# A relative-attention layer with FP4 feed-forward: the first unit's loads in another order, token copies on another engine

**Trace summary.** How to read it: one execution, slowest core, us unless ns; L and a number is a source line. 1 busy time by engine, 2 the same in 40 slices (tenths; PEclk the granted TensorE clock), 3 DMA queues, 4 the chain that set the end, 5 groups by cost and what they waited for, 6 DMA issues and landing times. The chain is left out here.

```text
span 923.4 us, 52048 instructions
## 1 busy us (share of the span) xinstructions
PE 848.0 (92%) x22945; PEld 636.0 (69%) x22945; DVE 739.3 (80%) x1128; ACT 718.4 (78%) x1446; POOL 458.3 (50%) x692
## 2 busy tenths in 40 slices
PE   4667999999999999999999999999999999999833
PEld 2424888788887675677887775777877766777613
DVE  4449989898988986888988976888988967888276
ACT  3524888888888887888888888888888878888621
POOL 3461983121213755895423637994234747983111
PEclk9767999999999999999999999999999999999965
DMA  9831222122121121111221111111121111110000
GB/s 240 255 100 36 57 56 56 54 56 55 56 57 55 55 56 30 54 55 45 59 68 50 48 51 49 41 50 56 56 66 56 55 46 40 54 49 12 15 0 12
DMA packets 39138, 54.51 MB, mean 59 GB/s; under 512 B 8952, under 2 KB 30520, under 8 KB 38712
## 3 DMA queue, kind: packets, MB, share of 16 engines
q1 hardware_dynamic: 35856, 48.86, 18.5%
q10 hardware_dynamic: 3056, 2.32, 1.0%
HBM read 45.12 MB, written 5.77 MB: 55 GB/s over the span
## 5 line engine op out<-in xcount | busy, mean ns | idle before, releaser
L961 ACT ACTIVATE et<-banks 128x512 f32<-128x512 f32 x1024 | 595.8, 600 | 71.2 <-PE banks L776 20.7
L776 PE MATMUL banks<-qst,kst 98*32 98x288 bf16 (+15 forms) x5056 | 426.2, 341 | 1.0 <-ACT et L961 0.7
L1109 DVE CUSTOM_DVE_ANT_0 masked_scores<-banks,strip 128x1024 bf16<-128x1024 f32 x272 | 332.5, 1223 | 70.1 <-PE banks L725 56.9
L815 PE MATMUL banks<-et,vst 128*32 128x128 f32 x8704 | 349.2, 272 | 0.5 <-POOL et L1356 0.5
L1114 DVE TENSOR_REDUCE mx<-banks 128x1 f32<-128x1024 f32 x240 | 293.7, 1224 | 50.0 <-PE banks L719 25.4
L815 PEld LDWEIGHTS banks<-et,vst 128*32 128x32 f32 x8704 | 257.8, 110 | 45.2 <-issue 2.3
L776 PEld LDWEIGHTS banks<-qst,kst 98*32 98x32 bf16 x5056 | 163.1, 96 | 61.6 <-ACT et L961 16.5
L1356 POOL TENSOR_TENSOR et<-ex,own_sb 128x512 f32<-128x512 f32 x64 | 81.9, 1280 | 247.8 <-ACT ex L956 236.6
L719 PE MATMUL banks<-kst,qst 96*32 96x512 bf16 (+13 forms) x2560 | 190.6, 340 | 14.7 <-DVE mx L1109 7.7
L725 PE MATMUL banks<-kst,qst 96*32 96x512 bf16 (+11 forms) x2496 | 195.5, 348 | 3.3 <-DVE mx L1114 2.9
L719 PEld LDWEIGHTS banks<-kst,qst 96*32 96x32 bf16 x2560 | 76.8, 97 | 43.0 <-DVE mx L1109 15.1
(11 more groups left out here) (176 smaller groups left out, 850.6 us busy)
## 6 DMA issues: line engine op xcount, KB each, us to landing
kst<-parts_k SPq DMA_DIRECT2D x128, 96.0 KB
kst<-parts_k SPq DMA_DIRECT2D x128, 64.0 KB
qst<-parts_q SPq DMA_DIRECT2D x128, 48.0 KB
kst<-parts_k SPq DMA_DIRECT2D x128, 32.0 KB
qst<-parts_q SPq DMA_DIRECT2D x128, 32.0 KB
parts_q<-prt SPq DMA_DIRECT2D x21, 128.0 KB, 4.4
turn_sb<-turn SPq DMA_DIRECT2D x8, 256.0 KB, 7.2
qst<-parts_q SPq DMA_DIRECT2D x128, 16.0 KB
```

Source lines behind the costliest of these rows:

```text
L776: ins = pe.matmul(o[32 * g:32 * g + 32, c], kst[0:STACK_ROWS, r, v, j], qst[0:STACK_ROWS, r, v, c], start=(c.start == 0), stop=(c.stop == ...
L815: ins = pe.matmul(pv_bank[32 * x:32 * x + 32, out_cols], vst[:, u % 3, jb, :], et[:, g, 128 * x:128 * x + 128], start=(p == 0), stop=(p == T),
L961: act.activation(et[:, n % ETS, :], piece(m), ACT.Exp, scale=SCALE).then_inc(piece_taken, 1)
L1109: dve.tensor_tensor_reduce(out=masked_scores[:, e % SLOTS, :], in0=slot(e), in1=strip[:, at:at + 1024], scale=1.0, scalar=-3.0e38, op0=ALU ...
```

**Starting point.**

| | before |
|---|---|
| median of 3 runs | 927.3 us (927.04 to 927.47) |
| profiled execution, its own time | 925.17 us |
| its span in the trace | 923.4 us |
| TensorE busy | 848.0 us (92%) |
| VectorE busy | 739.3 us (80%) |
| ScalarE busy | 718.4 us (78%) |
| GpSimd busy | 458.3 us (50%) |
| mean granted TensorE clock | 0.955 of full |

**Computes.**

```python
Q, K, V = heads(x @ Wq), heads(x @ Wk), heads(x @ Wv)
term1 = einsum('bhqd,bhkd->bhqk', Q, K)
term2 = einsum('bhqd,kd->bhqk', Q, r)          # r: sines and cosines of distance
term3 = einsum('hd,bhkd->bhk', u, K)[:, :, None, :]
term4 = einsum('hd,kd->hk', v, r)[None, :, None, :]
scores = (term1 + term3 + _rel_shift(term2 + term4)) / sqrt(dk)
x = layernorm(x + einsum('bhqk,bhkd->bqhd', softmax(scores), V) @ Wo + bo)
gate, y = fp4_linear(x, w_gate), fp4_linear(x, w_up)
x = layernorm(x + fp4_linear(silu(gate) * y, w_down))
```

**Change tried.** The stack load is cut in two. Unit 0's keys are loaded as soon as the last key parts are stored, ahead of the last queries' stores on SyncE's queue; its queries are loaded from ScalarE's queue. The fixed rows of each stack (`key_stack`) are loaded between the chunks, and count on that stack's semaphore; the turn table has three buffers, and its loads no longer stand behind the fixed rows. x by token (`xb`) is loaded after chunk 1, and the feed-forward weights in unit 0 of the second block, their split into size and sign in unit 1. VectorE copies tiles 1, 3, 5 and the ten from 6 on; ScalarE keeps 0, 2 and 4. The passes of GpSimd and VectorE over all 16 token tiles (`natq` plus u, `zprod`, the sum `z`, `xb` plus bias) are cut into four quarters, three of them in later units (the bias pass in units 2, 6, 10 and 14).

```diff
@@ -102,15 +102,20 @@
     return ap.rearrange("p (n o) -> p n o", o=1).to_broadcast([shape[0], shape[1], n])
 
 
-def load_stack(sp, part_k, part_q, u, qst, kst, loaded):
-
-    r, h, q0 = u % STACKS, u % H, QB * (u // H)
+def load_keys(sp, part_k, u, kst, loaded):
+
+    r, h = u % STACKS, u % H
     rows = slice(h * DK, h * DK + DK)
     for first, p, n in K_RUNS:
         at = first * DK
         for v in range(2):
             src = part_k[p, rows, :].unsqueeze(0).to_broadcast([n, DK, S])
             sp.dma_start(kst[at:at + n * DK, r, v, :], src).then_inc(loaded, 16)
+
+
+def load_queries(sp, part_q, u, qst, loaded):
+
+    r, h, q0 = u % STACKS, u % H, QB * (u // H)
     for kind in (QU, RA):
         for first, n in Q_RUNS:
             at = (TYPE_ROWS if kind == RA else 0) + first * DK
@@ -118,6 +123,16 @@
             one = part_q[kind, h, 0, :, q0:q0 + QB]
             src = bass.AP(tensor=one.tensor, offset=one.offset, ap=[[S + 1, n * DK], [ahead, 2], [1, QB]])
             sp.dma_start(qst[at:at + n * DK, r, :, :], src).then_inc(loaded, 16)
+
+
+def load_stack(sp, part_k, part_q, u, qst, kst, loaded):
+    load_keys(sp, part_k, u, kst, loaded)
+    load_queries(sp, part_q, u, qst, loaded)
+
+
+def load_fixed(sp, a, r, kst, loaded):
+
+    sp.dma_start(kst[TYPE_ROWS:STACK_ROWS, r, :, :], a["key_stack"]).then_inc(loaded, 16)
 
 
 def program(nc, a, out):
...
@@ -179,7 +193,7 @@
             wqs = sbp("wqs", [128, C], F32)
             wk = sbp("wk", [128, C], F32)
             bias = sbp("bias", [128, 3], F32)
-            turn = sbp("turn_sb", [128, 2, 2, 512], F32)
+            turn = sbp("turn_sb", [128, 3, 2, 512], F32)
             val = sbp("val", [128, 3, 2, 512], F32)
             w1 = sbp("w1", [128, 2 * C], F32)
             w2 = sbp("w2", [128, 2 * C], F32)
@@ -199,39 +213,44 @@
                         for n in range(2):
                             src = a["turn"][n, :, 512 * c:512 * c + 512].rearrange("(o d) s -> o d s", o=1) \
                                 .to_broadcast([H, DK, 512])
-                            sp.dma_start(turn[:, c % 2, n, :], src).then_inc(in_turn[c], 16)
+                            sp.dma_start(turn[:, c % 3, n, :], src).then_inc(in_turn[c], 16)
 
                     for c in range(4):
                         end = 512 * c + 512 + (c == 3)
                         sp.dma_start(xT[:, 512 * c:end], a["xT"][:, 512 * c:end]).then_inc(in_x[c], 16)
                         if c < 2:
                             load_turn(c)
-                    for r in range(STACKS):
-                        sp.dma_start(kst[TYPE_ROWS:STACK_ROWS, r, :, :], a["key_stack"]).then_inc(fixed_in, 16)
+                    load_turn(2)
+                    sp.wait_ge(turned, 2)
+                    load_turn(3)
+                    load_fixed(sp, a, 0, kst, stack_in[0])
 
                     for c in range(4):
+                        at = slice(512 * c, 512 * c + 512)
+                        sp.wait_ge(lo_done[KK], c + 1)
+                        sp.dma_start(part_k[:, :, at].rearrange("k p s -> p k s"), prt[:, KK, :, at]) \
+                            .then_inc(parts_out[KK], 16)
+                        if c == 3:
+                            sp.wait_ge(parts_out[KK], 64)
+                            load_keys(sp, part_k, 0, kst, stack_in[0])
+                        for n in (QU, RA):
+                            sp.wait_ge(lo_done[n], c + 1 + (n == RA))
+                            c1 = S + (n == RA) if c == 3 else 512 * c + 512
+                            for p in range(3):
+                                sp.dma_start(part_q[n, :, p, :, 512 * c:c1], prt[:, n, p, 512 * c:c1]) \
+                                    .then_inc(parts_out[n], 16)
                         if c < 2:
-                            sp.wait_ge(turned, 2 * c + 2)
-                            load_turn(c + 2)
-                        for n in (KK, QU, RA):
-                            at = slice(512 * c, 512 * c + 512 + (c == 3 and n == RA))
-                            sp.wait_ge(lo_done[n], c + 1 + (n == RA))
-                            if n == KK:
-                                sp.dma_start(part_k[:, :, at].rearrange("k p s -> p k s"),
-                                             prt[:, n, :, at]).then_inc(parts_out[n], 16)
-                                continue
-                            for p in range(3):
-                                sp.dma_start(part_q[n, :, p, :, at], prt[:, n, p, at]).then_inc(parts_out[n], 16)
-                    for n in (KK, QU, RA):
-                        sp.wait_ge(parts_out[n], 64 if n == KK else 192)
-                    load_stack(sp, part_k, part_q, 0, qst, kst, stack_in[0])
+                            for r in range(c + 1, 2 * c + 2):
+                                load_fixed(sp, a, r, kst, stack_in[r])
+                    sp.wait_ge(parts_out[QU], 192)
+                    sp.wait_ge(parts_out[RA], 192)
 
                 @block.tensor
                 def _(pe):
                     def by_token(t):
 
                         if t >= 2:
-                            pe.wait_ge(nat_taken, t - 1)
+                            pe.wait_ge(nat_taken[t % 2], t // 2)
                         both = banks[:, 6 + t % 2, :].rearrange("p (k n c) -> p k n c", k=2, n=2)
                         pe.matmul(both[:, :, 0, :], xT[:, 128 * t:128 * t + 128],
                                   w1[:].rearrange("p (k c) -> p k c", k=2), start=True, stop=True)
@@ -269,15 +288,12 @@
                     act.dma_start(no_next[:], a["no_next"]).then_inc(in_rest, 16)
                     act.dma_start(urow[:], a["L0_attn_u"].rearrange("(o h) d -> o (h d)", o=1)
                                   .to_broadcast([128, C])).then_inc(in_rest, 16)
-                    act.dma_start(xb[:], a["L0_attn_x"].rearrange("b (t p) c -> p (b t) c", p=128)) \
-                        .then_inc(xb_in, 16)
-                    act.dma_start(borow[:], a["L0_attn_bo"].rearrange("(o c) -> o c", o=1)
-                                  .to_broadcast([128, C])).then_inc(xb_in, 16)
+
                     def by_token(t):
                         act.wait_ge(nat_done, t + 1)
-                        act.copy(natq[:, t, :, :].rearrange("p n c -> p (n c)"), banks[:, 6 + t % 2, 0:256])
-                        act.copy(natv[:, t, :, :].rearrange("p n c -> p (n c)"), banks[:, 6 + t % 2, 256:512]) \
-                            .then_inc(nat_taken, 1)
+                        act.copy(natq[:, t, :, :].rearrange("p n c -> p (n c)"), banks[:, 6, 0:256])
+                        act.copy(natv[:, t, :, :].rearrange("p n c -> p (n c)"), banks[:, 6, 256:512]) \
+                            .then_inc(nat_taken[0], 1)
 
                     for c in range(4):
                         at = slice(512 * c, 512 * c + 512)
@@ -293,12 +309,24 @@
                             act.copy(prt[:, n, 1, at], res[:, n, :]).then_inc(mid_done[n], 1)
                         if c >= 1:
                             by_token(2 * c - 2)
-                            by_token(2 * c - 1)
-                    for t in range(6, T):
-                        by_token(t)
+                        if c == 1:
+                            act.dma_start(xb[:], a["L0_attn_x"].rearrange("b (t p) c -> p (b t) c", p=128)) \
+                                .then_inc(xb_in, 16)
+                            act.dma_start(borow[:], a["L0_attn_bo"].rearrange("(o c) -> o c", o=1)
+                                          .to_broadcast([128, C])).then_inc(xb_in, 16)
+
+                    act.wait_ge(parts_out[QU], 144)
+                    act.wait_ge(parts_out[RA], 144)
+                    load_queries(act, part_q, 0, qst, stack_in[0])
 
                 @block.vector
                 def _(dve):
+                    def by_token(t):
+                        dve.wait_ge(nat_done, t + 1)
+                        dve.tensor_copy(natq[:, t, :, :].rearrange("p n c -> p (n c)"), banks[:, 6 + t % 2, 0:256])
+                        dve.tensor_copy(natv[:, t, :, :].rearrange("p n c -> p (n c)"), banks[:, 6 + t % 2, 256:512]) \
+                            .then_inc(nat_taken[t % 2], 1)
+
                     dve.memset(prt[:, RA, :, S:S + 1], 0.0).then_inc(lo_done[RA], 1)
                     dve.wait_ge(in_w, 64)
                     for c in range(4):
@@ -307,9 +335,9 @@
                         dve.wait_ge(proj_done, 3 * c + 2)
                         dve.tensor_scalar(val[:, QU, c % 2, :], q, bias[:, 0:1], None, ALU.add).then_inc(whole[QU], 1)
                         dve.wait_ge(in_turn[c], 32)
-                        dve.scalar_tensor_tensor(term[:, 0, :], q, bias[:, 1:2], turn[:, c % 2, 0, :],
+                        dve.scalar_tensor_tensor(term[:, 0, :], q, bias[:, 1:2], turn[:, c % 3, 0, :],
...
@@ -323,6 +351,10 @@
                         dve.wait_ge(mid_done[RA], c + 1)
                         dve.tensor_tensor(prt[:, RA, 2, at], res[:, RA, :], prt[:, RA, 1, at],
```

(108 more changed lines are left out.)

**Predicted.** The prediction took the first 85 us, a chain where TensorE waits, as the place to gain, TensorE being busy afterwards. 7 + 1.7 - 0.5, about 8 us off 927.3, gave 919 us, between 914 and 924.

**After the run.** The edit hardly moved the run time (+0.32%).

The change made the kernel slower: 929.43 us (928.16 to 931.73, median of 12 runs) beside 927.02 us before in the same comparison, a ratio of 1.0032 [1.0023, 1.0041] (taken over all runs, so it isn't the quotient of the two medians). That is 0.3%, small but clear of the noise. The forecast was 919 us, at most 924.

What follows compares the result with a forecast made beforehand.

Steps and rivals of the forecast that it cites:

- the first matmul 7 us earlier: Start of the second block: first score matmul near 50.7 us instead of 57.76, 7 us earlier, through earlier keys and queries.
- 1 us of hand-over: Between the token tiles' end and the first score matmul: about 1 us left, with keys and queries landed before.
- the chunks 2.5 us earlier: First block: less waiting for the turn table, some 1.5 us back for VectorE's copies; last token copy follows, 2.5 us earlier.
- The wait of 3.82 us for the turn table: Third chunk of the first block: a third buffer and loads no longer ahead of the table should remove most of it.
- Unit 0's gain: Unit 0, bound by VectorE: the sum over all tokens took 2.28 us, only a quarter stays there, 1.7 us less.
- What is given back: Later units: the other quarters of the sum and most of GpSimd's token passes move there, costing 0.5 us.
- one way to end slower: Steady units: some 11 us of GpSimd's passes delay its masked pieces, TensorE waits for all; about 930 us, slower 0.04.

**Why the prediction was wrong.**

**The main cause.** The kernel became 2.4 us slower because of the new order on SyncE's queue: the six loads of unit 0's keys were put ahead of the last six query stores. The first block can't end before these stores have landed. SyncE first waited 6.1 us for the key store to land, then spent 3.8 us on the key loads, so the query stores were issued from 49.1 to 52.9 us, 8.3 us later than before (40.8 to 44.5). The last token copy ended at 51.9 us, but the second block began only at 57.1, beside 53.0 before. With the key loads put back behind the stores, and all else of the change kept, the second block began at 49.5 us and the kernel took 921.75 us, 0.5% less than before the change and 7.7 us less than with it. About 5 us of that are the block's end, which came 0.3 us after the last token copy instead of 5.2; the rest is in the last paragraph of this part.

**The step that failed: the first matmul 7 us earlier.** The forecast counted the keys and queries of unit 0 to land early, and 1 us of hand-over from the last token copy to the first score matmul. It looked at what the first matmul waited for, not at what the first block's end waits for. The operands did come early enough: the first matmul no longer waited for them but for the block's end, with TensorE idle for 6.03 us, and came at 57.12 us, 0.6 us earlier than before. The forecast also took the keys to be loaded right after their own store; that store landed 6.5 us after its issue, 2.5 before. Nor did the other order give the 7 us: with the key loads behind the stores the block ended early, but the matmul then waited for its keys until 52.98 us, 4.8 us earlier than before the change.

**The step ahead of it, the chunks 2.5 us earlier, failed too, at little cost.** The wait of 3.82 us for the turn table went. In its place ScalarE stood 3.81 us while it issued the bias row's load behind that of x, moved to that point by the change; the last key store gained 0.6 us. With the two loads moved behind unit 0's query loads the key store came 2.1 us earlier, and the time did not change (929.17 us): the query stores still stood behind the key loads, and beside x's load they took longer to land.

**Unit 0's gain, forecast at 1.7 us, was 2.2, and was lost a step later.** Unit 0's maximum followed the first matmul by 11.8 us, before by 14.0: the sum fell by 1.6 us, and the add of 0.61 us behind it, which the forecast left out, went to the last quarter. With the 0.6 us of the first matmul the maximum came 2.9 us earlier. The forecast took this to reach the end. But the shift rows (two small transfers made from that maximum, which the transposed scores need) stand in SyncE's queue behind the loads of stacks 1 and 2, which begin with the second block. In the packets of three traces these loads kept the queue busy for 18 to 20 us from the block's start: from 53.0 to 72.7 us before, from 57.1 to about 76.5 after, from 49.5 to 67.3 with the key loads put back. After the change the rows were sent at 72.2 us, in the middle of them, and were there at 78.5. TensorE idled meanwhile, and its granted clock stayed at half (1.2 GHz): over the same stretch of the span, 54 to 88 us, the mean is 0.50 after and 0.60 before. The windows of the two kernels, after first (window, its length, busy us of PE, PEld, DVE, ACT and POOL, then the clock, DMA share, GB/s):

```profile
54.00:88.00 34.00, 23.97 (x307) 8.76 (x311) 23.82 (x35) 8.16 (x15) 8.26 (x16) 0.50 0.28 78
```

```profile
54.00:88.00 34.00, 23.35 (x352) 9.30 (x356) 27.66 (x38) 9.52 (x18) 17.02 (x16) 0.60 0.28 77
```

With the shift rows sent ahead of stack 2, the transposed scores began at 75.0 us, but stack 2 then came late, TensorE waited 4.21 us for it at unit 2, and the kernel took 929.89 us. So the late start of the whole queue is the loss, not the place of one load in it. The Trainium skill, "DMA: Bandwidth & Descriptors", section "Queues, rings and completion order", says that SyncE's and ScalarE's DMAs each have a queue of their own and that each DMA engine takes the descriptors of one queue in order. The trace agrees: the two small shift transfers took 6.3 us behind stack 2's loads and less than 2.9 us when these stood behind them.

**What is given back was mis-sized: 0.5 us forecast, 2.2 measured.** The forecast allowed 0.5 us for the quarter passes moved into later units. Matched one by one with those of the kernel before, the exponentials fell back by 2.2 us between units 3 and 13. With the passes whole again that loss was gone from the trace; the kernel took 928.40 us, 1.0 us less, since the longer start of unit 0 gave part of it back. That the quarters cost the 2.2 us is so shown; how it splits is read from the trace of the change and not tested. The first 0.7 us were GpSimd's: its quarter pass in unit 3 came between the steps of the weights' rounding, which left it no idle time, and the shift reached TensorE late, as the waits of the kernel after from 116 to 126 us show:

```profile
PE banks L788 <- POOL nhl L1402: 0.5, 1, 0.5
```

The next 1.3 us, in unit 12, were VectorE's. Its last quarter ends with an add that met GpSimd's masking and took as long as that did, and TensorE waited for the half after it:

```profile
209.39 1.28 POOL L1414 TENSOR_TENSOR et<-ex,own_sb 128x512 f32<-128x512 f32 x1 [6.17 <-ACT ex L988]
209.40 1.42 DVE L1209 TENSOR_TENSOR mx<-mx,no_next_sb 128x64 f32<-128x64 f32 x1
...
212.13 0.61 PE L758 MATMUL banks<-kst,qst 96*32 96x512 bf16 x8 [1.15 <-DVE mx L1154]
```

The last 0.4 us of the 2.2 were not followed further. The forecast named one way to end slower, at about 930 us: GpSimd's moved passes delay its masked pieces and TensorE waits 11 us for them. That this is near the measured 929.4 us is luck: the place was right in part, but only 0.7 us were GpSimd's, by way of the shift and not of the masked pieces, and the rest of the loss came from the start and from VectorE.

**What the forecast's sum comes to without the failed step, and what stays open.** With the key loads behind the stores the first matmul came 4.8 us earlier than before the change (7 forecast), unit 0 took 2.2 us less (1.7 forecast) and 2.4 us were given back (0.5 forecast): 4.6 us, and the kernel took 4.7 us less than the kernel before in the same comparison (921.75 beside 926.43). But in that trace the chunks ended 2.9 us earlier than in the trace of the change, and nothing in the edit reaches back to them. Of these, 1.7 us came of ScalarE's stall at the bias row's load, 2.1 us there and 3.8 with the change, and the rest was there at the first key store; why both differ isn't shown, so that part of the 7.7 us is measured, not explained. GpSimd's and VectorE's other quarters were not tried one by one.

**What to carry to other kernels.**

Before a load is moved ahead of a store, ask what the store releases: here six loads, put first to serve one matmul sooner, delayed the stores that the whole next block waited for by 8.3 us, 3.8 of them for the loads' own issue and the rest for the store that the loads had to wait for. Putting them back made the kernel 7.7 us faster, about 5 of them by the block's earlier end. A gain at the start counts only after the next transfer in the same queue has been followed through: here it ended in a wait for two small rows, and moving those made the next stack late. An engine that is idle half of the time on average (GpSimd here) may have no idle time in the very stretch to which work is moved: the quarter passes of GpSimd and VectorE cost 2.2 us.

**What the runs showed of the hardware.**

An add of VectorE with two inputs in SBUF took 0.61 us in the kernel before, with GpSimd idle, and 3.28 us where it met a GpSimd pass of 4.50 us (the change with its passes over all 16 tiles made whole again); a quarter of its size, in the change, took 1.42 us beside a GpSimd operation of 1.28 us that had begun 0.01 us earlier. VectorE's sum over 16 tiles, with one input, took 2.28 us in the kernel before though a GpSimd pass ran beside it for most of that time:

```profile
65.58 4.54 POOL L1371 TENSOR_TENSOR xb<-xb,borow 128x2048 f32<-128x2048 f32 x1
...
68.41 2.28 DVE L1163 TENSOR_REDUCE mx<-et 128x256 f32<-128x2048 f32 x1
...
70.72 0.61 DVE L1166 TENSOR_TENSOR mx<-mx,no_next_sb 128x256 f32<-128x256 f32 x1
```

The Trainium skill, "SBUF — State Buffer", section "Who interferes with whom", says that a VectorE instruction with two SBUF inputs contends with a GpSimd instruction that reads SBUF, and that one with at most one SBUF input, outside VectorE's two-port modes, does not; the rows agree.

Issuing a DMA can hold an engine: with the change ScalarE's queue took 4.10 us to issue the bias row's load right behind that of x by token, 0.36 us to issue the load of `own` later, and ScalarE's next copy stood 3.81 us for it. In four other traces with the same order of loads that issue took 2.40, 2.85, 3.75 and 4.34 us.
